# The order of a turn in three large attentions, and a later inversion in two small ones

### Which function is being tuned?

```python
q = xq @ wq + bq ; k = xkv @ wk + bk ; v = xkv @ wv + bv      # per head
scores = (q . k) * scale + mask
attn = softmax(scores)                                        # along the keys
x = x + gate * (concat(attn @ v) @ wo + bo)
```

### What was edited?

In `attention`:

- TensorE's order in a turn becomes scores, k, transposes, product with v, output, q, v. The product is that of `p1`, no longer `p2`, and v is that of `nxt`, no longer `p1`. The output follows in the same turn as the product of the batch's second half.
- PSUM is shared out anew: one bank for q and k, one for v, one for the first half of the transposes and the output, one for the second half and the product.
- Both halves of the normalisation are GpSimd's, behind one reciprocal of all eight sums, where VectorE had the first half and each half had its own reciprocal.
- ScalarE makes both halves of the exponentials at the end of its turn; before, the first half stood at its start.

In `attention_small` the inversion of group g, the multiplication and the output projection come two batches later.

```diff
 def steps(b, h):
-    ended = None if h == 1 or (known and not 4 <= i <= NU + 2) else b - 2
+    ended = None if h == 0 or (known and i < 3) else b - 1
 # GpSimd
     if p1:
-        normalise(pool, p1, 1, rc1_done, norm1_done)
-    if p1 and p1.h == 1 and nxt:
-        split_source(p1.b + 1)
+        normalise(pool, p1, 0, norm0_done)
+        normalise(pool, p1, 1, norm1_done)
+    if now and now.h == 1 and nxt:
+        split_source(now.b + 1)
 # TensorE
         scores(now)
-    if ended is not None:
-        multiply_out(ended)
-    if nxt:
-        project_q(nxt)
-    if p2:
-        if ended is not None:
-            pe.wait_ge(out_read, ended + 1)
-        multiply_values(p2)
     if nxt:
         project_k(nxt)
     if p1:
         transpose(p1, 0)
         transpose(p1, 1)
-        project_v(p1)
+        multiply_values(p1)
+    if ended is not None:
+        multiply_out(ended)
+    if nxt:
+        project_q(nxt)
+        project_v(nxt)
 # VectorE
     if p1:
-        invert_sums(p1, 0, rc0_done)
-        normalise(dve, p1, 0, rc0_done, norm0_done)
+        invert_sums(p1)
     if now:
         dve.wait_ge(scores_done, now.n)
-        mask_and_max(now, 0, lambda: invert_sums(p1, 1, rc1_done) if p1 else None)
-    elif p1:
-        invert_sums(p1, 1, rc1_done)
+        mask_and_max(now, 0)
+        mask_and_max(now, 1)
+        copy_v(now)
     if ended is not None:
         add_output(ended)
     if nxt:
         copy_q(nxt)
-    if now:
-        mask_and_max(now, 1)
-    if p1:
-        copy_v(p1)
 # ScalarE
-    if now:
-        exponentials(now, 0)
     if p2:
         copy_result(p2)
     if nxt:
         copy_k(nxt)
     if p1:
         copy_transposes(p1, 0)
         copy_transposes(p1, 1)
     if now:
+        exponentials(now, 0)
         exponentials(now, 1)
...
 # attention_small
 def finished(b):
-    return b // 4 - 1 if b % 4 == 3 and b >= 7 else None
+    return b // 4 - 2 if b % 4 == 1 and b >= 9 else None
 # ScalarE
-    if b % 4 == 2 and b >= 6:
-        invert(b // 4 - 1)
+    if b % 4 == 0 and b >= 8:
+        invert(b // 4 - 2)
```

More of the change, by code:

```diff
@@ L459, in attention @@
     (q_done, q_ready, k_done, k_ready, wv_hi_done, wv_ready, v_done, v_ready, kv_hi_done, kv_copied, scores_done, scores_read,
-     max_done, nb_ready, exp_done, rc0_done, rc1_done, norm0_done, norm1_done, tr_done, at_ready, av_done, o_ready, out_done, out_read,
+     max_done, nb_ready, exp_done, rc_done, norm0_done, norm1_done, tr_done, at_ready, av_done, o_ready, out_done, out_read,
      resid_done) = (
@@ L464, in attention @@
             "kv_hi_done", "kv_copied",
-            "scores_done", "scores_read", "max_done", "nb_ready", "exp_done", "rc0_done", "rc1_done", "norm0_done", "norm1_done", "tr_done",
+            "scores_done", "scores_read", "max_done", "nb_ready", "exp_done", "rc_done", "norm0_done", "norm1_done", "tr_done",
             "at_ready", "av_done", "o_ready", "out_done", "out_read", "resid_done"))
@@ L472, in attention @@
     S = [k.bank2[0], k.bank2[1]]
-    TR = [k.bank[4], k.bank[5]]
-    X, Y = k.bank[6], k.bank[7]
+    TO, TA, QK, V = k.bank[4:8]
     at = 0
@@ L511, in steps @@
         p2 = None if known and not 2 <= i <= NU + 1 else Unit(b=b - 1, h=h, n=i - 1)
-        ended = None if h == 1 or (known and not 4 <= i <= NU + 2) else b - 2
+        ended = None if h == 0 or (known and i < 3) else b - 1
         return now, nxt, p1, p2, ended
     def turns(eng, step):
-        for b in range(3):
+        for b in range(2):
             for h in range(2):
@@ L520, in turns, with normalise @@
         with eng.Fori(0, (B - 4) // 2) as p:
-            for b in (3 + 2 * p, 4 + 2 * p):
+            for b in (2 + 2 * p, 3 + 2 * p):
                 for h in range(2):
                     step(*steps(b, h))
-        for b in (B - 1, B, B + 1):
+        for b in (B - 2, B - 1, B):
             for h in range(2):
                 step(*steps(b, h))
-    def normalise(eng, u, part, rc_done, norm_done):
+    def normalise(eng, u, part, norm_done):
         some = slice(4 * part, 4 * part + 4)
@@ L574, in project_q @@
                 def project_q(u):
-                    wait_past(pe, k_ready, u.n - 1)
+                    pe.wait_ge(k_ready, u.n)
                     for c in range(nch):
                         at = u.h * qw + c * P
-                        ins = pe.matmul(X[:, c * P:(c + 1) * P], a.wq[:, at:at + P], tokens(a.q_src, u.b * P, P),
+                        ins = pe.matmul(QK[:, c * P:(c + 1) * P], a.wq[:, at:at + P], tokens(a.q_src, u.b * P, P),
                                         start=True, stop=True)
@@ L582, in project_k @@
                 def project_k(u):
-                    pe.wait_ge(q_ready, u.n)
+                    wait_past(pe, q_ready, u.n - 1)
                     for c in range(nch):
                         at = u.h * qw + c * P
-                        ins = pe.matmul(X[:, c * P:(c + 1) * P], a.wk[:, at:at + P], tokens(a.kv_src, u.b * P, P),
+                        ins = pe.matmul(QK[:, c * P:(c + 1) * P], a.wk[:, at:at + P], tokens(a.kv_src, u.b * P, P),
                                         start=True, stop=True)
@@ L591, in project_v @@
                     pe.wait_ge(kv_copied, u.b + 1)
-                    wait_past(pe, o_ready, u.n - 1)
+                    wait_past(pe, v_ready, u.n - 1)
                     if isinstance(u.b, int) and u.b == 0:
@@ L595, in project_v @@
                     cols = slice(u.h * qw, (u.h + 1) * qw)
-                    pe.matmul(Y[:, 0:qw], kv_hi[:, :], wv_hi[:, cols], start=True, stop=False)
-                    pe.matmul(Y[:, 0:qw], kv_hi[:, :], wv_lo[:, cols], start=False, stop=False)
-                    pe.matmul(Y[:, 0:qw], kv_lo[:, :], wv_hi[:, cols], start=False, stop=True).then_inc(v_done, 1)
+                    pe.matmul(V[:, 0:qw], kv_hi[:, :], wv_hi[:, cols], start=True, stop=False)
+                    pe.matmul(V[:, 0:qw], kv_hi[:, :], wv_lo[:, cols], start=False, stop=False)
+                    pe.matmul(V[:, 0:qw], kv_lo[:, :], wv_hi[:, cols], start=False, stop=True).then_inc(v_done, 1)
                 def scores(u):
@@ L608, in transpose @@
                 def transpose(u, part):
-                    pe.wait_ge(norm1_done if part else norm0_done, u.n)
+                    if part:
+                        wait_past(pe, o_ready, u.n - 1)
+                        pe.wait_ge(norm1_done, u.n)
+                    else:
+                        if u.h == 1:
+                            wait_past(pe, out_read, u.b)
+                        pe.wait_ge(norm0_done, u.n)
                     for n in range(4):
-                        ins = pe.transpose(TR[part][:, n * P:(n + 1) * P], probs[u.h][:, 4 * part + n, :], k.ident[:, :])
+                        ins = pe.transpose((TA if part else TO)[:, n * P:(n + 1) * P], probs[u.h][:, 4 * part + n, :], k.ident[:, :])
                     ins.then_inc(tr_done, 1)
@@ L620, in multiply_values @@
                         rows = slice(j * a.hd, (j + 1) * a.hd)
-                        ins = pe.matmul(Y[rows, c * P:(c + 1) * P], value_weight(u.h, hd), at_t[:, pos * P:(pos + 1) * P],
+                        ins = pe.matmul(TA[rows, c * P:(c + 1) * P], value_weight(u.h, hd), at_t[:, pos * P:(pos + 1) * P],
                                         start=True, stop=True)
@@ L626, in multiply_out @@
                     pe.wait_ge(o_ready, 2 * b + 2)
-                    pe.wait_ge(v_ready, NU if isinstance(b, int) and b == B - 1 else 2 * b + 3)
                     for c in range(2 * nch):
-                        ins = pe.matmul(Y[:, 0:P], a.wo[:, c * P:(c + 1) * P], o_t[:, c * P:(c + 1) * P],
+                        ins = pe.matmul(TO[:, 0:P], a.wo[:, c * P:(c + 1) * P], o_t[:, c * P:(c + 1) * P],
                                         start=(c == 0), stop=(c == 2 * nch - 1))
@@ L656, in _ @@
                 first = Unit(b=0, h=0, n=1)
+                project_k(first)
                 project_q(first)
-                project_k(first)
+                project_v(first)
                 turns(pe, step)
@@ L666, in copy_q @@
                     if a.qb is None:
-                        dve.tensor_copy(q_t[u.h], X[:, 0:qw]).then_inc(q_ready, 1)
+                        dve.tensor_copy(q_t[u.h], QK[:, 0:qw]).then_inc(q_ready, 1)
                     else:
-                        dve.tensor_tensor(by_chunk(q_t[u.h]), by_chunk(X[:, 0:qw]), over(a.qb[:, u.h * nch:(u.h + 1) * nch], P),
+                        dve.tensor_tensor(by_chunk(q_t[u.h]), by_chunk(QK[:, 0:qw]), over(a.qb[:, u.h * nch:(u.h + 1) * nch], P),
                                           ALU.add).then_inc(q_ready, 1)
@@ L675, in copy_v, with mask_and_max @@
                     if a.vb is None:
-                        dve.tensor_copy(v[u.h], Y[:, 0:qw]).then_inc(v_ready, 1)
+                        dve.tensor_copy(v[u.h], V[:, 0:qw]).then_inc(v_ready, 1)
                     else:
```

(28 more changed lines are left out.)

### What did one profiled run look like?

One profiled execution on the slowest core, in us unless ns is written; L12 is line 12 of the kernel. 1 busy time (PEld: TensorE's weight loads), 2 busy tenths in 40 slices (PEclk: granted clock), 3 DMA queues, 4 the chain that ended last, 5 costly groups with the idle time before them and its releaser, 6 DMA issues. The chain is left out here.

```text
span 3803.3 us, 77715 instructions
## 1 busy us (share of the span) xinstructions
PE 3420.9 (90%) x26495; PEld 2687.8 (71%) x26590; DVE 2512.9 (66%) x4490; ACT 2483.6 (65%) x6381; POOL 514.4 (14%) x767
## 2 busy tenths in 40 slices
PE   7999988999876679779999989999899998889998
PEld 5888866777554345458888868888688886557776
DVE  4777758888454545367777757777566665567776
ACT  4777766888444424455555557777577776759997
POOL 2222210000111100100101012222122221001000
PEclk8999999999898689889999989999899999979999
DMA  3000000000222042100000000000000000000000
GB/s 87 1 0 0 0 1 17 12 11 1 72 67 54 16 112 57 47 17 9 17 8 9 0 7 0 0 0 0 1 1 0 0 0 0 1 12 12 17 6 22
DMA packets 92367, 65.92 MB, mean 17 GB/s; under 512 B 39896, under 2 KB 77472, under 8 KB 92192
## 3 DMA queue, kind: packets, MB, share of 16 engines
q1 hardware_dynamic: 92192, 63.59, 6.3%
HBM read 44.68 MB, written 18.89 MB: 17 GB/s over the span
## 5 line engine op out<-in xcount | busy, mean ns | idle before, releaser
L1651 DVE TENSOR_TENSOR f_h_lo<-f_h,f_h_hi 128x512 fp32r<-128x512 f32 x832 | 594.2, 717 | 173.3 <-ACT f_h_hi L1606 163.0
L1604 ACT ACTIVATE f_h<-score,b 128x512 f32<-128x512 f32 x544 | 377.8, 694 | 75.1 <-PE score L1507 50.3
L1606 ACT ACTIVATE f_h_hi<-score,b 128x512 fp32r<-128x512 f32 x544 | 375.9, 691 | 0.0
L1505 PE MATMUL score<-f_x_hi,f_w_hi 128*128 (+1 forms) x832 | 351.4, 422 | 15.3 <-DVE f_x_lo L1624 15.3
L1505 PE MATMUL bank<-f_h_hi,f_w_hi 128*128 128x512 f32 x832 | 326.6, 393 | 1.4 <-DVE f_h_lo L1651 1.0
L1507 PE MATMUL score<-f_x_lo,f_w_hi 128*128 (+1 forms) x832 | 327.1, 393 | 0.0
L1506 PE MATMUL score<-f_x_hi,f_w_lo 128*128 (+1 forms) x832 | 325.6, 391 | 0.0
L1507 PE MATMUL bank<-f_h_lo,f_w_hi 128*128 128x512 f32 x832 | 324.4, 390 | 0.0
L1506 PE MATMUL bank<-f_h_hi,f_w_lo 128*128 128x512 f32 x832 | 323.5, 389 | 0.0
L1596 ACT ACTIVATE f_silu<-score 128x512 f32<-128x512 f32 x256 | 153.2, 599 | 220.5 <-PE score L1507 220.3
L749 ACT ACTIVATE work_layer<-work_layer 128x128 f32<-128x128 f32 x512 | 199.1, 397 | 123.1 <-DVE work_layer L695 123.1
(11 more groups left out here) (337 smaller groups left out, 8461.6 us busy)
## 6 DMA issues: line engine op xcount, KB each, us to landing
qk_rows<-work_layers SPq DMA_DIRECT2D x16, 512.0 KB, 4.6
work_layers<-qk_rows SPq DMA_DIRECT2D x128, 64.0 KB
o_rows<-work_layers SPq DMA_DIRECT2D x128, 64.0 KB
work_layers<-o_rows SPq DMA_DIRECT2D x32, 256.0 KB, 3.0
raw_experts<-in_L_ffn_W SPq DMA_DIRECT2D x16, 256.0 KB, 3.0
raw_experts<-in_L_ffn_We SPq DMA_DIRECT2D x16, 256.0 KB, 2.9
work_layer<-in_x SPq DMA_DIRECT2D x8, 256.0 KB, 3.5
work_layer<-in_ctx SPq DMA_DIRECT2D x8, 256.0 KB, 3.7
```

Of the source, the lines that this page charges most:

```text
L1505: pe.matmul(bank, wh[:, at:at + P], hi, start=first, stop=False)
L1604: act.activation(slot(h, j % NH), HBANK[j], fn, bias=f.b1[:, at:at + 1]).then_inc(h_ready, 1)
L1606: act.activation(slot(hh, j), HBANK[j], fn, bias=f.b1[:, at:at + 1]).then_inc(hi_ready, 1)
L1651: dve.tensor_tensor(slot(hl, j), slot(h, j % NH), slot(hh, j).bitcast(F32), ALU.subtract).then_inc(lo_ready, 1)
```

### How fast was the old version?

| what | value |
|---|---|
| median of 3 runs | 3806.95 us |
| profiled execution, its own time | 3804.99 us |
| its span in the profile | 3803.3 us |
| mean granted TensorE clock | 0.947 |
| TensorE busy | 3420.9 us (90%) |
| VectorE busy | 2512.9 us (66%) |
| ScalarE busy | 2483.6 us (65%) |
| GpSimd busy | 514.4 us (14%) |
| 70 to 535 us (a0): TensorE, VectorE, ScalarE, GpSimd busy | 426.7, 354.7, 327.5, 96.2 us |
| 2225 to 2700 us (a3) | 435.2, 350.1, 332.8, 99.8 us |
| 2720 to 3195 us (a4) | 447.9, 284.7, 330.9, 100.8 us |

### Faster or slower?

The edit cost 1.4% of the run time.

The changed kernel takes 3859.95 us (median of 4 runs, 3856.36 to 3873.92) where the kernel before takes 3809.14 us (4 runs). The ratio is 1.0139, with a 95% interval of 1.012 to 1.0159: 51 us slower. The profiled execution of the changed kernel is the slowest of its four (3873.92 us, span 3871.8 us), so the two traces differ by 68.5 us and not by 51.

The account below looks back on a forecast made before the run. TensorE was taken to set the pace in the large attentions. From 3807 us, +105 (large attentions' net), +15 (GpSimd's second pass) and -20 (small attentions) gave 3907 us; predicted 3905 us, range 3850 to 3970.

Parts of the forecast that it names:

- the new pause: Large attentions: TensorE idles about 1.0 us for ScalarE's copies of the transposes in each of 3 x 64 units, 192 us.
- the wait for VectorE's copy of q: Large attentions: TensorE's one listed wait, ahead of the k projection, once a pair of units; the new order gives back 87 us.
- the ring: Large attentions: copies, exponentials, inversion, two GpSimd passes and transposes grow to about a unit's length, adding 15 us.
- TensorE is seldom idle: Small attentions: why only 20 us were counted although ScalarE waits 54.5 us for the transfers of the sums.
- the term of the small attentions: Small attentions: inverting two batches later removes most of ScalarE's waits for the transfers of the sums, 20 us less.
- the term for GpSimd's pass: Large attentions: the normalisation's second GpSimd pass costs another 1.04 us a unit and lengthens the ring, 15 us more.
- the net of the large attentions: Large attentions: 192 us of new idling for ScalarE's copies less 87 us of removed waits for q, +105 us.

### Why was the prediction right, and where it missed?

The main cause of the measured slowdown: in the new order the product with v follows the transposes with nothing between, and TensorE stands idle for ScalarE's copies of the transposes, 1.04 to 1.09 us in each of the 192 units (half a batch's heads each) of the three large attentions. The new order of the large attentions alone made the kernel 100.6 us slower. The later inversion in the small attentions alone made it 41.9 us faster, and that is why only 51 us are left of the loss.

- Forecast: the new pause costs about 1.0 us a unit, 192 us, and the wait for VectorE's copy of q, which the old order had ahead of the k projection, gives back 87 us, net 105 us. This mechanism was right. The new order alone made the kernel 100.6 us slower, and the traces give +28.1, +29.2 and +49.5 us for the three attentions, 106.8 in all. The attention without a mask, whose old wait was half as long, loses most. The pause was read off the trace of the kernel before, as the distance from the start of the v projection to the end of ScalarE's copies (0.98 us).
- How close that number came is in part luck. From start to start of the weight loads, in the steady turns of the two traces, the pause costs 2.20 to 2.24 us a pair of units (from the transposes to what follows them, two units together: 1.75 us before, 3.95 to 3.99 us after), and 1.17, 1.12 and 0.57 us come back in the three attentions (from the product to what follows it: 3.22, 3.17 and 2.62 us before, 2.05 us after). Over 32 pairs each that is 212 us less 92 us, 120 us: the pause was taken 20 us too small and what comes back 5 us too small. The stages grew by some 13 us less than their steady turns would give; where the difference lies at their ends was not looked into.
- That the pause is where the time goes was tested by filling it. With the q projection moved into it alone, the product's wait vanished and the kernel took 3818.7 us, 41 us less than the changed kernel's 3860. The move had a cost of its own: q was now ready early, but VectorE copied it only behind the output's addition, and the next scores waited for the copy. With the copy ahead of the addition as well the kernel took 3760.2 us, 100 us less than the changed kernel.
- The pause isn't the only bound of the new order. With half of the normalisation off GpSimd on top of these two moves the kernel took 3706.0 us, 54 us less again; the same edit was worth 6 us while the pause stood.
- Forecast: GpSimd's second pass lengthens the ring (exponentials, reciprocal, GpSimd's passes, transposes, copies, and exponentials again), 15 us more. This step failed. In the changed kernel, taking that pass off GpSimd gave 6 us, with overlapping intervals, and left a unit of the first large attention at 7.81 us beside 7.82; in 480 us of that attention TensorE's transposes waited for GpSimd twice, 0.7 us together. While the pause stood, the second pass was hidden behind it.
- Forecast: the later inversion is worth 20 us, since "TensorE is seldom idle" for ScalarE's waits. The direction was right and this term was half the measured size: alone the later inversion gave 41.9 us. In the steady part of the first small attention before the change, TensorE waited 25.9 us for ScalarE's exponentials, and its granted clock was 0.91 over 150 us: the slice of 15 us in which a wait of ScalarE for the transfer (3.5 us and more) ended, or the slice behind it, read 0.77 to 0.89, the others 1.00. After the change the clock is 1.00 and 21.0 instead of 16.2 matmuls are made a microsecond. The seven waits of ScalarE ahead of the last group, 24 us together, are gone, the last is down from 9.5 to 3.7 us, and the stage is 37 us shorter. In the second small attention six such waits, 11 us together, are gone and the last is down from 9.5 to 3.0 us, but there the granted clock was 1.00 already, and the stage gained 6 us.
- The sum came out as 3907 us, and the prediction as 3905 us in a range of 3850 to 3970, with 3859.95 measured, near the low end: the kernel lost 51 us where about 100 were forecast. Of the 47 us by which the sum was too high, 22 are missing in the term of the small attentions, 15 are the term for GpSimd's pass, and 4 are the net of the large attentions; the rest is within the spread of the runs.

What was only argued: how the 37 us in the first small attention divide into stalls and low clock was not taken apart by a run. Why the changed kernel's runs spread over 17.6 us was not looked into.

### What carries over to other kernels?

When a product is moved right behind its operand's copy on another engine, read the pause from the old trace: the distance from where the engine would be free to where the copy ends, times the count. Here that gave 0.98 us, where the steady turns show 1.10 us a unit. Keep something of that length in between, as the old order did. Work that is moved to fill a pause must also be taken away in its new place: q moved alone gave 41 us, and 59 us more once VectorE copied it ahead of the output's addition. And a wait that is removed shows the next one: the pause had covered a second pass on GpSimd, whose removal gave 6 us while the pause stood and 54 us after, so an edit that brings nothing is worth another try after the pause is filled.

### What did the hardware show that was not expected?

GpSimd's pass of the normalisation, over 128x512 elements, took 1.04 us while VectorE ran no such pass, and 1.55 us when VectorE ran its own, with two inputs in SBUF, at that time. In the stretch 2240 to 2590 us of the kernel with q in the pause and its copy first, both passes on GpSimd:

```profile
L531 POOL TENSOR_TENSOR work_attention<-work_attention 128x512 f32<-128x512 f32 x97 | 98.9, 1041 | 227.7 <-DVE work_attention L702 227.7
```

and of the same kernel with the first half on VectorE, where both start behind the same reciprocal:

```profile
L531 POOL TENSOR_TENSOR work_attention<-work_attention 128x512 f32<-128x512 f32 x50 | 77.3, 1546 | 249.5 <-DVE work_attention L701 249.5
...
L531 DVE TENSOR_TENSOR work_attention<-work_attention 128x512 f32<-128x512 f32 x50 | 34.6, 692 | 1.7
```

VectorE's pass stays at 0.69 us and GpSimd's grows by half. The Trainium skill, page "GPSIMD Engine Reference", section "1. Specifications", says that GpSimd shares its SBUF interfaces with VectorE and contends with VectorE instructions that have two SBUF inputs; the trace agrees. So splitting the normalisation ended GpSimd's work 0.5 us sooner after the reciprocal (1.55 instead of 2.04 us), not 1.0 us, and still gave 54 us once the pause no longer hid it.
